# A pre-norm attention and feed-forward block: the head re-ordered by quarters, the feed-forward weights loaded eight steps later

### Which function is being tuned?

```python
x = x + attn(layernorm(x), wq, wk, wv, wo)  # x 1024x256; 16 heads of 128; rotary q, k; each query
                                            # sees itself and the 127 keys before it; softmax; @ wo
x = x + ffn(layernorm(x), w1, b1, w2, b2)   # w1 1024x256, w2 256x1024, both made ternary:
# scale = max(mean|w|, 1e-8); w_t = clip(round(w / scale), -1, 1)
# h = gelu(x @ w1_t.T + b1); y = h @ w2_t.T + b2
```

### Which lines change?

In the head, x is normalised and transposed in quarters of 256 columns, with the statistics of the first half taken in two parts. The first two pieces of x, the identity and the value weights are loaded ahead of the query and key weights of head 0. The four value fills of pair 0 run in the head, between the projections, and steps 0 to 2 are written out with an order of their own on each engine. In the first four swaps ScalarE's queue issues one of the two DMAs. The feed-forward weights are loaded in steps 10 to 17 in place of 1 to 8, their absolute sums are taken in steps 18 to 25 (before 10 to 17), and the means and the ternary pieces also start eight steps later. The second layer norm only changes in names.

```diff
@@ -236,8 +236,8 @@
 
             return 8 <= n < STEPS - 3
 
-        MEANS_AT = 20
-        BELOW_AT = 25
+        MEANS_AT = 28
+        BELOW_AT = 33
         PIECES = 8
 
         def piece(k, i):
@@ -251,7 +251,10 @@
...
-        xt_banks = {(0, 0): SC, (0, 1): SC, (1, 0): PR, (1, 1): [PT, OT]}
+        xt_banks = [PR, [PT, OT]]
+
+
+        PARTS = [(0, 0, 2), (0, 2, 4), (0, 4, 8), (1, 0, 4), (1, 4, 8)]
 
         block = ctx.enter_context(nc.Block())
 
...
+            def first_half_of_swap(m):
+                sp.wait_ge(sin_done, m + 1)
+                sp.dma_start(swapped[m % 2][0:HD // 2, :], by_sin[m % 2][HD // 2:HD, :]).then_inc(swap_in[m % 2], 16)
+
...
-            for i in range(2):
+            def load_x(i):
                 sp.dma_start(xres[:, 2 * i:2 * i + 2], xv[:, 2 * i:2 * i + 2]).then_inc(x_in[i], 16)
+
+            load_x(0)
+            load_x(1)
+            sp.dma_start(ident_sb[:], ident).then_inc(ident_in, 16)
+            load_v(0)
             load_head(0)
-            sp.dma_start(ident_sb[:], ident).then_inc(ident_in, 16)
-            for i in range(2, 4):
-                sp.dma_start(xres[:, 2 * i:2 * i + 2], xv[:, 2 * i:2 * i + 2]).then_inc(x_in[i], 16)
+            load_x(2)
+            load_x(3)
             load_table(0, sin_sb)
-            load_v(0)
             load_table(0, cos_sb)
+            load_head(1)
             load_table(1, sin_sb)
-            load_head(1)
             load_table(1, cos_sb)
             sp.dma_start(in_prev_sb[:], in_prev).then_inc(mask_in, 16)
             sp.dma_start(mask_sb[:].rearrange("p b q -> p (b q)"), mask_t).then_inc(mask_in, 16)
-            swap(0)
-            swap(1)
+            first_half_of_swap(0)
             sp.wait_ge(qklo_done, 1)
             load_head(2)
-            swap(2)
-            swap(3)
-            sp.wait_ge(vlo_done, 1)
-            load_v(1)
-            sp.wait_ge(qklo_done, 2)
-            load_head(3)
-            load_o(0)
-            for n in range(STEPS - 4):
+            for m in range(1, 4):
+                first_half_of_swap(m)
+            swap(4)
+            swap(5)
+            for n in range(2, STEPS - 4):
                 p, s = n // 8, n % 8
                 swap(n + 4)
-                if 1 <= n <= 8:
-                    load_w12(n - 1)
-                if n == 10:
+                if 10 <= n <= 17:
+                    load_w12(n - 10)
+                if n == 2:
+                    sp.wait_ge(vlo_done, 1)
+                    load_v(1)
+                if n == 3:
+                    sp.wait_ge(qklo_done, 2)
+                    load_head(3)
+                if n == 4:
+                    load_o(0)
+                if n == 6:
+                    sp.wait_ge(qklo_done, 3)
+                    load_head(4)
+                if n == 18:
                     sp.dma_start(b1_sb[:], b1).then_inc(bias_in, 16)
                     sp.dma_start(b2_sb[:], b2.rearrange("(a d) -> a d", a=1).broadcast_to([P, D])).then_inc(bias_in, 16)
-                if s == 3 and p < PAIRS - 2:
+                if s == 3 and 0 < p < PAIRS - 2:
                     sp.wait_ge(qklo_done, 2 * p + 3)
                     load_head(2 * p + 4)
                 if s == 7 and p < PAIRS - 2:
...
+            def transpose_quarter(q):
+                if q >= 2:
+                    pe.wait_ge(xt_lo_done, q - 1)
+                for i in range(2):
+                    t = 2 * q + i
+                    pe.wait_ge(xn_ready, t + 1)
+                    for kd in range(KD):
+                        tr = nc.tensor.transpose(SC[q % 2][:, kd * 256 + i * P:kd * 256 + (i + 1) * P],
+                                                 xnorm[:, t, kd * P:(kd + 1) * P], ident_sb[:])
+                tr.then_inc(xt_ready, 1)
+
...
                 n = 0
                 for kd in range(KD):
-                    if split is not None:
-                        pe.wait_ge(xt_lo_done, split + kd + 1)
...
+                if v < 4:
+                    pe.wait_ge(xt_lo_done, v + 1)
...
@@ -538,35 +566,46 @@
                             last.then_inc(y_done, 1)
 
             pe.wait_ge(consts_set, 1)
-            keep_warm(VO[0], 13)
+            keep_warm(VO[0], 10)
             pe.wait_ge(ident_in, 16)
-            transpose_x(0, 0)
-            keep_warm(VO[0], 7)
-            project(0, 0)
-            project(1)
+            transpose_quarter(0)
+            keep_warm(VO[0], 2)
+            transpose_quarter(1)
+            keep_warm(VO[0], 2)
             project_v(0)
             project_v(1)
-            transpose_x(0, 1)
-            project(2, KD)
-            for n in range(STEPS):
+            project(0)
+            transpose_quarter(2)
+            project(1)
+            transpose_quarter(3)
+            project_v(2)
+            project(2)
+            project(3)
+            project_v(3)
+            scores(0)
+            scores(1)
+            project(4)
+            project(5)
+            transpose_probs(0)
+            scores(2)
+            weigh_v(0)
+            transpose_probs(1)
+            project(6)
+            weigh_v(1)
+            for n in range(3, STEPS):
                 if n == MEANS_AT:
                     means_of_abs()
                 if turned_first(n):
                     transpose_probs(n - 1)
                 scores(n)
-                if n == 0:
-                    project(3)
-                    fill(0)
-                if n > 0 and not turned_first(n):
+                if not turned_first(n):
                     transpose_probs(n - 1)
                 if n + 4 < CHUNKS:
                     project(n + 4)
-                if n > 0:
-                    fill(n)
+                fill(n)
                 if n == STEPS - 1:
-                    transpose_x(1, 0)
-                if n > 0:
-                    weigh_v(n - 1)
+                    transpose_half(0)
+                weigh_v(n - 1)
             ffn1(0)
...
+            def xt_hi_quarter(q):
+                act.wait_ge(xt_ready, q + 1)
+                copy(xT_hi[:, :, q * 256:(q + 1) * 256],
+                     SC[q % 2][:].rearrange("p (k t) -> p k t", k=KD)).then_inc(xt_hi_done, 1)
...
+            def second_half_of_swap(m):
+                act.wait_ge(sin_done, m + 1)
+                act.dma_start(swapped[m % 2][HD // 2:HD, :], by_sin[m % 2][0:HD // 2, :]).then_inc(swap_in[m % 2], 16)
...
 
             nc.scalar.preload_act_table(ACT.Exp)
+            vhi(0)
+            xt_hi_quarter(0)
             qkhi(0)
-            xt_hi(0, 0)
-            vhi(0)
+            xt_hi_quarter(1)
+            copy_v(0)
+            copy_v(1)
             qkhi(1)
-            copy_v(0)
-            xt_hi(0, 1)
+            xt_hi_quarter(2)
+            second_half_of_swap(0)
+            xt_hi_quarter(3)
+            second_half_of_swap(1)
+            copy_v(2)
             rothi(0)
+            second_half_of_swap(2)
             rothi(1)
-            copy_v(1)
-            for n in range(STEPS):
+            qkhi(2)
+            copy_v(3)
+            second_half_of_swap(3)
+            rothi(2)
+            exps(0)
+            scale_probs(0)
+            rothi(3)
+            exps(1)
+            scale_probs(1)
+            ot_hi(0)
+            exps(2)
+            rothi(4)
+            scale_probs(2)
+            rothi(5)
+            for n in range(3, STEPS):
                 p, s = n // 8, n % 8
-                if n >= 2:
...
@@ -699,8 +762,8 @@
                     ohi(p)
                 if s == 2 and p == PAIRS - 1:
                     ohi(p)
-                if 10 <= n < 18:
-                    abs_sums(n - 10)
...
-            def moments(ln, half):
-                hs = slice(half * 4, half * 4 + 4)
-                for t in range(half * 4, half * 4 + 4):
+            def moments(part):
...
+            def normalise(part, first=None, end=None):
+                ln, t0, t1 = PARTS[part]
+                dve.wait_ge(rstd_ready, part + 1)
+                for t in range(t0 if first is None else first, t1 if end is None else end):
                     nc.vector.tensor_scalar(xnorm[:, t], xres[:, t], mv[:, t, 0:1], rstd[:, t:t + 1],
...
+            def xt_lo_quarter(q):
+                dve.wait_ge(xt_hi_done, q + 1)
+                ts = slice(q * 256, (q + 1) * 256)
+                tt(xT_lo[:, :, ts], SC[q % 2][:].rearrange("p (k t) -> p k t", k=KD), xT_hi[:, :, ts].bitcast(F32),
...
@@ -851,37 +920,63 @@
 
             nc.vector.memset(mean_ones[:], 1.0 / NW)
             nc.vector.memset(minus_half[:], -0.5).then_inc(consts_set, 1)
-            for t in range(4):
+            tile_stats(0, 0)
+            tile_stats(0, 1)
+            moments(0)
+            tile_stats(0, 2)
+            tile_stats(0, 3)
+            moments(1)
+            normalise(0)
+            normalise(1)
+            xt_lo_quarter(0)
+            tile_stats(0, 4)
+            xt_lo_quarter(1)
+            for t in range(5, NT):
```

(155 more changed lines are left out.)

19 lines of the change are left out of this document (10 added, 9 removed).

### What did one profiled run look like?

One profiled execution on the slowest core, in us unless ns is written; L12 is line 12 of the kernel. 1 busy time (PEld: TensorE's weight loads), 2 busy tenths in 40 slices (PEclk: granted clock), 3 DMA queues, 4 the chain that ended last, 5 costly groups with the idle time before them and its releaser, 6 DMA issues.

```text
span 353.4 us, 6926 instructions
## 1 busy us (share of the span) xinstructions
PE 340.2 (96%) x2410; PEld 315.9 (89%) x2410; DVE 270.7 (77%) x605; ACT 206.6 (58%) x628; POOL 224.0 (63%) x182
## 2 busy tenths in 40 slices
PE   7887989999999999999999999999999999989996
PEld 7876768999999999999999999999999999968986
DVE  4875867768876887889888987787788876878682
ACT  2424855687677556655665566656665566466280
POOL 2325878667767678898898897676767487230400
PEclk9989989999999999999999999999999999999999
DMA  7826465543333333333333333333322232000001
GB/s 220 213 58 173 127 166 152 130 105 78 91 86 81 81 86 87 92 89 92 89 91 89 91 90 91 92 90 76 91 54 56 57 89 61 0 3 0 32 30 59
DMA packets 29025, 31.25 MB, mean 88 GB/s; under 512 B 3392, under 2 KB 20288, under 8 KB 28992
## 3 DMA queue, kind: packets, MB, share of 16 engines
q1 hardware_dynamic: 28992, 30.82, 34.0%
HBM read 12.98 MB, written 1.05 MB: 40 GB/s over the span
## 4 chain that ended last, share of the span: by engine, by line
PE 85%; DVE 6%; POOL 3%; DMA 3%; issue 1%; ACT 1%; SPq 0%; POOLq 0%; DVEq 0%
PE PR L397 23%; PE OT L476 13%; PE SC L449 12%; PE VO L414 12%; PE VO L431 12%; PE PT L460 4%; PE PR L504 2%; PE VO L511 2%; PE SC L504 2%; DMA swapped<-by_sin 2%; POOL gT_lo L992 1%; PE SC L511 1%; POOL turn L987 1%; DMA xres<-in_x 1%; DVE stats L726 1%
## 5 line engine op out<-in xcount | busy, mean ns | idle before, releaser
L992 POOL TENSOR_TENSOR gT_lo<-turn,gT_hi 128x512 fp32r<-128x512 f32 x62 | 82.2, 1325 | 47.2 <-ACT gT_hi L622 47.0
L987 POOL TENSOR_TENSOR turn<-turn,swapped 128x512 f32<-128x512 f32 x62 | 80.2, 1293 | 25.7 <-DMA swapped<-by_sin 25.1
L627 ACT ACTIVATE probs<-SC,negmax 128x128 f32<-128x128 f32 x128 | 45.8, 363 | 80.6 <-DVE negmax L790 80.6
L801 DVE TENSOR_TENSOR probsT<-PT,mask_sb 128x512 f32<-128x512 f32 x64 | 44.1, 690 | 40.2 <-PE PT L460 40.1
L476 PE MATMUL OT<-probsT,v_sb 128*128 128x128 f32 x450 | 60.4, 276 | 1.6 <-DVE probsT L801 0.9
L476 PEld LDWEIGHTS OT<-probsT,v_sb 128*128 128x128 f32 x450 | 55.2, 191 | 2.9 <-DVE probsT L801 2.8
L634 ACT ACTIVATE probs<-probs,rinv 128x128 f32<-128x128 f32 x128 | 44.5, 394 | 19.1 <-DVE rinv L795 19.0
L397 PE MATMUL PR<-xT_hi,qk_lo 128*128 128x512 f32 x128 | 51.7, 404 | 2.0 <-DVE xT_lo L747 2.0
L397 PE MATMUL PR<-xT_lo,qk_hi 128*128 128x512 f32 x128 | 51.1, 399 | 0.0
L397 PE MATMUL PR<-xT_hi,qk_hi 128*128 128x512 f32 x128 | 50.9, 398 | 0.0
L449 PE MATMUL SC<-gT_hi,gT_lo 128*128 128x256 f32 (+1 forms) x128 | 41.5, 324 | 3.0 <-POOL gT_lo L992 3.0
(11 more groups left out here) (118 smaller groups left out, 841.7 us busy)
## 6 DMA issues: line engine op xcount, KB each, us to landing
swapped<-by_sin SPq DMA_DIRECT2D x128, 128.0 KB, 2.3
qk_raw<-in_wq SPq DMA_DIRECT2D x16, 128.0 KB, 2.6
qk_raw<-in_wk SPq DMA_DIRECT2D x16, 128.0 KB, 2.5
v_raw<-in_wv SPq DMA_DIRECT2D x8, 256.0 KB, 2.9
o_raw<-in_wo SPq DMA_DIRECT2D x8, 256.0 KB, 3.0
xres<-in_x SPq DMA_DIRECT2D x4, 256.0 KB, 3.3
w_raw<-in_w1t SPq DMA_DIRECT2D x4, 256.0 KB, 3.2
w_raw<-in_w2t SPq DMA_DIRECT2D x4, 256.0 KB, 3.1
```

The source lines that it names most:

```text
L627: nc.scalar.activation(probs[n % 2][:, i], SC[n % 2][:, i * 256 + P:(i + 1) * 256], ACT.Exp, bias=negmax[:, n % 2, i:i + 1], accum_out=row ...
L801: tt(probsT[:], PT[:, 0:256].rearrange("p (i q) -> p i q", i=2).unsqueeze(2).broadcast_to([P, 2, 2, P]), mask_sb[:].unsqueeze(1).broadcast ...
L987: tt(turn[m % 4][:], turn[m % 4][:], swapped[m % 2][:], ALU.add).then_inc(rot_done, 1)
L992: tt(rot_lo(head, c % 2)[:, half_of(c)], turn[m % 4][:], rot_hi(head, c % 2)[:, half_of(c)].bitcast(F32), ALU.subtract).then_inc(rotlo_don ...
```

### What were the times without the change?

| what | before |
|---|---|
| median of 3 runs | 352.41 us (350.9 to 352.82) |
| the profiled execution: its own time, its span | 355.15 us, 353.4 us |
| TensorE (PE) busy | 340.2 us, 96% of the span |
| VectorE (DVE), GpSimd (POOL), ScalarE (ACT) busy | 270.7, 224.0, 206.6 us |
| share of PE in the chain that ended last | 85% |
| median landing time of a swap DMA, from its issue | 2.3 us |
| first projection matmul starts | 10.04 us |
| 6 projection matmuls from 56.05 us on, in the chain that ended last | 1.39 us |

### Faster or slower?

The kernel now needs 1.0% less time.

The changed kernel takes 348.35 us (median of four executions, 347.75 to 349.69) against 352.62 us (350.90 to 352.92) for the kernel before: 4.3 us faster by the medians. The ratio of the two kernels is 0.9896 with a 95% interval of 0.9861 to 0.9932; it is not the quotient of these two medians, and stands for 3.7 us. A second comparison, among the experiments, gave 0.9907 (0.9892 to 0.9921), 3.3 us.

What follows compares the result with a forecast made beforehand. TensorE was taken to bound the kernel. Winnable 9.7 us after the first projection, plus 1.2 us from an earlier start, minus 5 us given back, made 5.9 us: 346.5 us, with a range of 343.0 to 350.5 us.

Steps and rivals of the forecast that it cites:

- The pool of 9.7 us: First 75 us, after the first projection: 6.5 us of TensorE waits and 3.2 us of low clock could be won.
- The feed-forward loads: Moved out of steps 1 to 8, where one swap took 4.36 us: the longest wait for gT_lo and its low clock go.
- The feared opposite: Steps 10 to 17: weight loads meet swaps, two waits like 1.8 us, each 1.7 us low clock; about 356.5 us; slower 0.06.
- The start: Head: quarters let first products begin once 256 columns are split; with halved statistics and normalising, a start 1.2 us earlier.
- What was given back: Head: first scores later, about 22.5 us; small waits between quarters and before step 2's scores, low clock behind one: 5 us.
- the 2.0 us wait for the second half of x: First 75 us: TensorE's wait for the second half of x, 2.0 us of the 6.5 us of waits counted as winnable.

### Why was the prediction right in its direction, and which terms missed?

The prediction was 346.5 us with a range of 343.0 to 350.5; measured were 348.35 us. The direction and the range held. The gain was put at 5.9 us; in the first comparison it was 4.3 us by the medians and 3.7 us by the ratio, in the second, tighter one 3.3 us (0.9907, interval 0.9892 to 0.9921).

"Undisturbed" below is a profile of the old head at a clock of 0.999, taken from the kernel before with nothing but the feed-forward loads moved, which left the time as it was.

**The main cause.** The head is a race between TensorE and the engines that turn the first chunks, the projected queries and keys, for the scores. The changed kernel wins 3.3 us because two things meet: the value fills stand where TensorE would wait for x and for the first scores, and chunks 2 and 3, which the scores of step 2 read, are finished earlier. Those scores start at 28.35 us, in place of 31.80 us undisturbed (33.60 us in the profile of before). Two runs took one side of this back. With two of the four value fills back behind the first scores the kernel was 2.5 us slower (0.9978, interval 0.9949 to 1.0007), with waits of 1.7 and 1.9 us and the scores of step 2 at 31.68 us. With chunk 3 back on GpSimd and ScalarE's cast of chunk 2 back behind the first softmax, but all fills early, it was 2.9 us slower (0.9989, interval 0.9964 to 1.0014), with a wait of 4.6 us before the scores of step 2, at 31.61 us. So either side alone keeps little, 0.8 and 0.4 us of 3.3 with an uncertainty of about 1 us.

Low clock is a part of both losses. At a clock of 1.00 the kernel with two late fills was about 2 us slower than the changed one, so it keeps over 1 us there; the kernel with the late chunks never ran at 1.00, and by its profile 2.3 us of a span that is 3.9 us longer are low clock, which leaves an estimate of 1.6 us for the wait itself. The two losses do not add up, and they are not cleanly apart: putting the fills back also held up ScalarE's cast of chunk 3 (30.28 us in place of 26.65 us), though TensorE waited only 0.3 us for that. That late chunks, with the low clock behind their wait, take most of the gain away is shown; that late fills alone would, with the cast left early, is not.

**The pool of 9.7 us.** The prediction held that 6.5 us of waits and 3.2 us of low clock could be won after the first projection. This is the step that missed. It took one profiled execution, of 355.15 us, for the kernel whose other runs had a median of 352.41. Of 62 executions of the kernel before, 53 ran at a mean clock of 0.998 or more, and none as low as the 0.990 of that profile; the 3.2 us are not in them. The wait of 1.8 us before the scores of step 6 was in that one execution as well: in a second profile it was absent. Undisturbed, the waits were 1.4 + 1.3 + 0.9 + 0.6 = 4.2 us. The gap between the execution's own time and the median stood beside the profile and was the sign.

**The feed-forward loads.** The prediction expected that moving them out of steps 1 to 8 ends that wait and its low clock. That mechanism was wrong. With the loads moved alone the kernel took 351.11 us (1.0001 of before, interval 0.9976 to 1.0026), and with the loads put back in the changed kernel 349.23 us (0.9913, interval 0.9885 to 0.9940, against 0.9907) and no such wait came back. A share of up to about 1 us in the new head is not excluded. The feared opposite, loads that meet swaps in the dense steps 10 to 17, did not come either: beyond 75 us TensorE's waits are 1.0, 0.4 and 0.3 us after and 0.9, 0.4 and 0.3 us before.

**The start.** It was estimated 1.2 us earlier, and came 1.1 us earlier (8.94 against 10.04 us; 8.73 and 9.98 in second profiles). The prediction gave the quarters of x and the halved statistics as the reason. In both profiles of the changed kernel the last wait was for another thing, the value weights, which ScalarE and GpSimd split; in three profiles of variants in which they landed sooner it was for x again, and the first product started at 9.13, 8.94 and 10.55 us. So both are about equally late, and that the quarters were needed was not tested. Putting the query and key weights back ahead of the value weights moved the first product by 0.3 to 0.5 us and left the time as it was (0.9904). What the earlier start is worth by itself was not shown.

**What was given back.** The prediction put 5 us on later scores, small waits and low clock behind one of them. The first scores were foreseen at 22.5 us and came at 22.32. The waits left behind the first product were 2.7 us, at full clock. With the regular sizes the same sum gives 4.2 + 1.0 - 2.7 = 2.5 us (the undisturbed start is 9.95 us), near the difference of the two spans (348.6 and 346.0 us). That undisturbed execution was the shortest of its ten, and 0.8 us of the 3.3 us are in no term of the sum. The forecast of 5.9 us came nearer than it deserved, since the pool was too large by 5.5 us and the remainder by 2.3 us: two errors that partly cancel, which is luck.

**The order of the second half.** The prediction counted the 2.0 us wait for the second half of x as winnable, and it was, but not by order alone. When the kernel before got only its second half of x and projection 3 earlier, in halves, the wait went and the kernel was 1.3 us slower (1.0037, interval 1.0018 to 1.0057). The first scores moved from 19.87 us (undisturbed) to 22.14 us, with the same work on VectorE ahead of them: it stood idle 1.3 us for the statistics of the second half from GpSimd, and took 1.1 us longer for two operations, beside which GpSimd split weights. This is read from one execution, 1.6 us above its kernel's median. In the changed kernel the first scores are as late (22.32 us), but the value fills fill that time.

**Unsettled.** The quarters, the statistics in parts, projections 3 to 5 moved ahead and ScalarE's queue for half of the first swaps were not undone one by one. GpSimd against VectorE for chunk 3 alone was worth 0.7 us (0.9928, with intervals that overlap), and moved the scores of step 2 to 29.52 us.

### What carries over to other kernels?

Compare a profiled execution with the median of the kernel's own runs before counting its waits as winnable: what it has above the median, most of all low clock and one late DMA, may be gone in the next execution. In a head in which several engines feed TensorE, ask of every piece of work moved ahead whether the data that end the next wait also come earlier; judge by the time at which the scores (or the like) start. When work is moved ahead on an engine that goes through its list in order, look at what it waits for there, since all behind it waits too, and at what the neighbouring engine does at that time.

### What did the runs show of the hardware?

Low clock behind a wait came by chance at about 2 us and in every execution at 4.6 us. The longest waits are those of each kernel's profile, the counts those of its executions with a mean clock of 0.995 or less:

| longest waits of TensorE in the head, us | executions at low clock |
|---|---|
| 1.3 (the changed kernel) | 1 of 8 |
| 1.4 (the kernel before with only the loads moved) | 3 of 10 |
| 2.0 (the kernel before) | 9 of 62, and 2 of 10 where it was run once more |
| 1.7 and 1.9 (two fills late) | 5 of 10 |
| 2.1 and 1.5 (second half of x early, old head) | 6 of 9 |
| 2.3 (chunk 3 on GpSimd) | 4 of 6 |
| 4.6 (chunks 2 and 3 late) | 10 of 10 |

With the feed-forward loads put back in the changed kernel it was one of seven, and the low clock of that one lay behind waits for x before the first product. Two profiles of the kernel before fell to 0.71 and 0.54 behind the wait of 2.0 us for x, while behind the changed kernel's wait of 1.3 us its profile shows 1.00. The two levels behind such means are 1.2 and 2.4 GHz: the stretch behind the 4.6 us wait shows 0.50.

The same sum of two 128x512 operands took 1.28 to 1.30 us on GpSimd and mostly 0.68 us on VectorE, 1.9 times as long. The Trainium skill, "GPSIMD Engine Reference", section "Elementwise — side-by-side cycle accounting", gives 1.96 for a float32 `tensor_tensor` add of 2048 elements; the 1.9 measured here at 512 is close to it.

Both engines were slower where such operations ran side by side. In both profiles of the changed kernel VectorE's two operations on chunk 3 took 0.86 and 0.99 to 1.00 us, and in the first GpSimd's split of weights beside them took 1.72 us in place of 1.28; VectorE's product with the sine table between them, one operand of which is in a bank that TensorE wrote, kept 0.68 us. No run moved one away from the other with all else kept.

The time that one load took from issue to landing was 3.7 to 4.7 us in six profiles with the same order of loads. A landing read from one profile can be off by a microsecond, and so can what is made of it: the load issued 1.02 us later took 3.9 us, within that spread.
